# A layer with a state-space block and experts on eight cores: low-part passes, history copies and a convolution tap change engines, with a new order of work

## The chip, the cores and the metric

The kernel runs on the 8 cores of one Trainium2 chip, the same program on each. The metric is the device time in microseconds (us) of the slowest core, as the median of several runs. Each core has TensorE (PE in the profile, with PEld for weight loads), VectorE (DVE), ScalarE (ACT), GpSimd (POOL), and SyncE (SP), which issues the DMAs here. Each engine works through its own list of instructions in order, and waits on semaphores for the others.

## What is computed

One transformer-like layer over 4 sequences of 1024 tokens and 256 channels: a layer norm, then a state-space block and a mixture of experts side by side, both added to the input. Cut to what matters here:

```python
xn = _layernorm(x)
# state-space block
xBC = zxbcdt[..., D_SSM:D_SSM + CONV_DIM]              # 2560 channels = 20 blocks of 128
conv = causal_depthwise_conv(xBC, conv_w)              # K = 4 taps a channel
xBC = silu(conv + conv_b)
dt = softplus(dt + dt_bias)
states = associative_scan(combine, (exp(-dt * exp(A_log)), dt * x * B))
y = einsum(states, C) + D_param * x
y = group_norm(y * silu(z)) * norm_w @ W_out + b_out
# experts: one shared and 8 routed (top 2 of a softmax)
h = silu(x @ W_gate) * (x @ W_up) * routed_weight
out = x + y + h @ W_down
```

## The kernel before

Each core has half a sequence, 512 tokens ("own"). To start its scan with the right state, it also computes the convolution, the decay and the states of the 512 tokens before them ("previous"). The weights come in fp32 and are split on the chip into a high and a low fp16 part, so that three fp16 matmuls (`pairs`, lines 605 to 608) stand for one fp32 product.

There are two large stages. The first is written out by hand: the list `MAIN` (line 106) gives steps by name and number, and each engine's program walks that list and issues those of its own instructions that belong to a step, in that order. After it comes the scan: 32 steps over 4 chunks and 8 groups of heads, then the gates and the product with `w_out`.

Steps of the first stage that matter here:

- `feed p` and `conv p`: two blocks of 128 channels of the previous tokens (18 blocks, 9 pairs). TensorE projects a block into a PSUM bank (line 615). ScalarE evicts it twice (`conv_input`, line 1043): once into `u` (ring of 4, `RU`), and once, multiplied by the last tap, into `acc` (ring of 8, `RACC`). VectorE adds the other three taps (`conv_taps`, line 1530, one instruction on line 1539 for a tap of a block, two blocks in turn). `silu p` is ScalarE's in place in `acc` (line 1059), `turn p` transposes on TensorE and copies back, `states p` multiplies.
- `ends p`: GpSimd copies the last three columns of `u` into `hist` (`keep_ends`, line 1290); they start the own tokens' convolution.
- `own p`, `own conv p`, `own silu p`: the same for the own tokens (20 blocks, 10 pairs). GpSimd writes the three columns ahead of each block (`pad`, line 1295). ScalarE may refill a block of `u` once the taps of the block four places back are done, and one of `acc` once the silu of the block eight places back is done (`own_step`, line 1112).
- `experts n`: TensorE computes gate and up of one of 17 blocks of the hidden width and spreads the routing weights. ScalarE takes the gate with a silu. `inner n` on VectorE multiplies the two and the routing weight (lines 1636 and 1642; each reads one operand from PSUM). `hidden high n` on ScalarE and `hidden low n` on GpSimd (`inner_low`, line 1307) make the two fp16 parts, and `down n` multiplies them by `w_down`. `inner n` waits for `hidden low n-2`.
- `split`, `split low`: the split of one of four pieces of `w_gu` (WGU) or `w_down` (WDOWN): ScalarE scales the piece in place and rounds it, GpSimd subtracts (`split_low` on GpSimd, line 1264). `high`, `low`: ScalarE rounds with the scale folded in, and VectorE scales and subtracts in one instruction (line 1436). Before, WGU piece 0 alone goes the second way; the other seven go the first.
- `dt`: the softplus and decay of all 1024 tokens on VectorE, 16 short instructions in a chain (`steps_dt`, line 1512). `tail`, `take tail`, `tail decay`, `weigh b`: the decay up to the end of the previous tokens, put onto B. `sums`, `cum`, `take cum`: the decays of the own tokens.
- `three banks`: GpSimd spreads the carried state (line 1312), two instructions.

VectorE's `split_low` counts pieces of one weight with one semaphore (`s_lo`), so they are done in order. SP issues the loads; `w_down` goes behind the low splits of `w_x`, as it lands where `w_x` lay.

## Time and profile before

| | us |
|---|---|
| runs of the kernel before, median of 3 | 356.93 (356.77 to 357.65) |
| the profiled execution, its own time | 356.72 |
| span of its slowest core, 7, from its first to its last instruction | 354.8 |
| spans of the eight cores | 347.9 to 354.8 |
| granted TensorE clock of the cores, mean share | 0.935 to 0.961 |

All rows are of core 7 in that one execution; times in them count from the span's start. A busy time is the time in which an engine had an instruction under way; instructions of one engine overlap a little at their ends, so a group's mean times its count is more than its busy time. In a row in order of time, "x6" stands for six instructions merged, and the us are those of all six.

### The profile page before, as it was taken

The numbers are of one execution on the slowest core, as the hardware profiler recorded it, in microseconds if no ns is written. First come the engines' busy times: TensorE is split into PE (matmuls) and PEld (weight loads), VectorE is DVE, ScalarE is ACT, GpSimd is POOL, SyncE is SP. The second block draws the span as 40 slices with busy tenths as digits, with TensorE's granted clock in tenths as the row PEclk, the third lists the DMA queues.
The fourth block names the chain that finished last, engine by engine and source line by source line (L and its number), as shares of the span: only waits on it lengthen the run. The fifth ranks groups of instructions, "written<-read, shape, count | busy, mean of one in ns | idle before, by whom it ended". The sixth has DMA issues, their size and how long they took to land.

```text
span 354.8 us, 6296 instructions; the slowest of 8 cores (347.9 to 354.8 us)
## 1 busy us (share of the span) xinstructions
PE 301.3 (85%) x2423; PEld 196.0 (55%) x2423; DVE 267.5 (75%) x473; ACT 209.5 (59%) x381; POOL 126.4 (36%) x115
## 2 busy tenths in 40 slices
PE   0746996926989999997996889999797999999996
PEld 0614852515444555443442345999594878647785
DVE  2178299899897358999999954878999754785443
ACT  1276289824889996966784725547474366974000
POOL 2135502654521409564314315333543231333200
PEclk9966998975899999999999969999998999999999
DMA  7995330000000000010000027105510100000001
GB/s 182 329 333 165 106 147 0 0 1 2 0 0 3 2 0 3 3 59 0 2 0 1 0 61 267 49 14 118 181 32 0 31 25 9 2 0 1 0 2 59
DMA packets 8157, 19.41 MB, mean 55 GB/s; under 512 B 1024, under 2 KB 5728, under 8 KB 7232
## 3 DMA queue, kind: packets, MB, share of 16 engines
q1 hardware_dynamic: 8128, 19.01, 16.9%
q8 instruction: 19, 0.31, 0.4%
q14 instruction: 10, 0.08, 0.1%
HBM read 17.96 MB, written 1.05 MB: 54 GB/s over the span
## 4 chain that ended last, share of the span: by engine, by line
PE 41%; DVE 37%; DMA 7%; issue 6%; ACT 5%; SPq 2%; DVEq 0%; POOL 0%; ACTq 0%; POOLq 0%
DVE late L1539 12%; PE bank L990 8%; DMA xbc<-w_gu 7%; DVE arena L1539 6%; PE bank L606 4%; PE bank L608 4%; PE bank L607 4%; PE bank L850 4%; PE bank L839 3%; PE bank L656 2%; PE bank L811 2%; DVE arena L1636 2%; DVE gu_l L1796 2%; PE bank L793 1%; DVE xbc L1738 1%
## 5 line engine op out<-in xcount | busy, mean ns | idle before, releaser
L1539 DVE SCALAR_TENSOR_TENSOR arena<-arena,parm 128x512 f32<-128x512 f32 x45 | 36.3, 853 | 4.8 <-ACT arena L1049 3.8
L1539 DVE SCALAR_TENSOR_TENSOR late<-arena,parm,late 128x512 f32<-128x512 f32 x42 | 37.2, 932 | 1.9 <-ACT late L1049 1.9
L1189 ACT ACTIVATE late<-bank,da 128x128 f32<-128x128 f32 x64 | 17.6, 383 | 23.2 <-PE bank L802 23.2
L1048 ACT ACTIVATE arena<-bank,ev_bias,ev_scale 128x512 f32<-128x512 f32 x29 | 22.7, 781 | 12.9 <-PE bank L608 8.3
L606 PE MATMUL bank<-xh,gu_h 128*128 128x512 f16 (+1 forms) x68 | 28.4, 418 | 1.3 <-ACT arena L1049 0.7
L990 PE MATMUL bank<-gu_l,xbc 128*128 128x256 f32 x128 | 28.9, 386 | 0.0
L607 PE MATMUL bank<-xl,gu_h 128*128 128x512 f16 (+1 forms) x68 | 28.1, 413 | 0.0
L608 PE MATMUL bank<-xh,gu_l 128*128 128x512 f16 (+1 forms) x68 | 27.9, 410 | 0.0
L990 PEld LDWEIGHTS bank<-gu_l,xbc 128*128 128x128 f32 x128 | 24.6, 193 | 4.3 <-DVE wd_l L1769 0.8
L1738 DVE SCALAR_TENSOR_TENSOR xbc<-xbc,parm,bank 128x128 f32<-128x128 f32 x64 | 19.2, 341 | 9.9 <-PE bank L850 9.4
L1539 DVE SCALAR_TENSOR_TENSOR late<-late,parm 128x512 f32<-128x512 f32 x27 | 26.6, 986 | 0.0
L1769 DVE SCALAR_TENSOR_TENSOR wd_l<-bank,gv,wd_l 128x256 f32<-128x256 f32 x32 | 14.0, 479 | 14.3 <-PE bank L990 13.5
L1319 POOL TENSOR_TENSOR arena<-sc,cf 128x1024 f32<-128x1024 f32 x8 | 16.0, 2003 | 23.4 <-DVE sc L1716 15.5
L1310 POOL TENSOR_TENSOR arena<-arena 128x512 f16<-128x512 f32 (+1 forms) x9 | 12.7, 1410 | 32.4 <-ACT arena L1110 32.4
L839 PE MATMUL bank<-arena 128*128 128x128 f32 x128 | 19.1, 293 | 3.4 <-DVE arena L1647 2.4
L656 PE MATMUL bank<-xbc 128*128 128x128 bf16 (+1 forms) x110 | 10.6, 260 | 11.5 <-DMA xbc<-w_x 11.0
L1189 ACT ACTIVATE arena<-bank,da 128x128 f32<-128x128 f32 x64 | 17.9, 386 | 4.1 <-PE bank L802 4.1
L1636 DVE SCALAR_TENSOR_TENSOR arena<-bank,in_scale,arena 128x512 f32<-128x512 f32 (+1 forms) x17 | 12.6, 743 | 10.1 <-PE bank L608 6.2
L1310 POOL TENSOR_TENSOR late<-arena,late 128x512 f16<-128x512 f32 x8 | 11.5, 1437 | 22.6 <-ACT late L1110 22.6
L839 PEld LDWEIGHTS bank<-arena 128*128 128x128 f32 x128 | 16.7, 198 | 5.0 <-DVE arena L1647 2.9
L606 PE MATMUL bank<-late,wx_h 128*128 128x512 f16 (+1 forms) x40 | 14.8, 378 | 5.3 <-DVE wx_l L1439 4.9
L1360 POOL TENSOR_TENSOR arena<-arena 128x512 f32<-128x512 f32 x8 | 10.7, 1340 | 22.3 <-ACT arena L1177 19.9
(260 smaller groups left out, 839.3 us busy)
## 6 DMA issues: line engine op xcount, KB each, us to landing
xbc<-w_x SPq DMA_DIRECT2D x4, 640.0 KB, 10.7
xbc<-w_down SPq DMA_DIRECT2D x1, 2176.0 KB, 9.6
arena<-c_rows SPq DMA_DIRECT2D x32, 64.0 KB, 2.2
gu_h<-w_z SPq DMA_DIRECT2D x1, 2048.0 KB, 8.4
gu_l<-w_out SPq DMA_DIRECT2D x1, 2048.0 KB, 11.7
xbc<-w_gu SPq DMA_DIRECT2D x1, 1152.0 KB, 23.9
arena<-x SPq DMA_DIRECT2D x2, 512.0 KB, 8.5
xbc<-w_gu SPq DMA_DIRECT2D x1, 1024.0 KB, 15.1
```

The costliest lines, as they stand in the source:

```text
L606: mm(o, wh, rh, start=start, stop=False)
L607: mm(o, wh, rl, start=False, stop=False)
L608: return mm(o, wl, rh, start=False, stop=stop)
L656: last = mm(b[0:m, 0:m], w, w, start=i == 0 and k == 0, stop=i == PIECES[j] - 1 and k + P >= width, skip_group_check=True)
L839: mm(b[:, span(pr)], sbd[:, g, pr * P:(pr + 1) * P], crep[:, g, :], start=pr == 0, stop=False, skip_group_check=True)
L990: last = mm(b[:, j * D:(j + 1) * D], xbc[:, n, span(2 * k + j)], wo[:, n, :], start=n == 2 * g, stop=n == 2 * g + 1)
L1048: fn(u[n % RU][:, TAPS - 1:UW], b[:, :], ACT.Identity, bias=ev_bias[:, j:j + 1], scale=ev_scale[:, j:j + 1])
L1189: ins = fn(lb[s % 4][:, span(h)], b[:, span(h)], ACT.Exp, bias=da_own[:, q, 4 * g + h:4 * g + h + 1])
L1310: gp.tensor_tensor(hl[f % DOWN_LAG][0:m, :], hin[f % 2][0:m, :], hh[f % DOWN_LAG][0:m, :], ALU.subtract).then_inc(s_hl.sem, 1)
L1539: ins = v.scalar_tensor_tensor(a, uu[:, j:j + TT], w, a, ALU.mult, ALU.add)
L1636: v.scalar_tensor_tensor(h, b[0:m, :], in_scale[0:m, 0:1], gact[n % 2][0:m, :], ALU.mult, ALU.mult).then_inc(d_done.sem, 1)
L1738: ins = v.scalar_tensor_tensor(xx, xx, d_par[:, 2 * g + k:2 * g + k + 1], b[:, span(k)], ALU.mult, ALU.add)
```

## The change

Work changes engines:

- Last tap of the previous blocks: ScalarE evicts once (`tap=False`); VectorE makes all four taps, the last as a scalar multiply and add with `conv_w` and `conv_b` (`j == TAPS - 1`). The own blocks keep the tap on ScalarE (`first=False`, `tap=True`).
- The history copy goes from GpSimd (`keep_ends`, gone with its step `ends`) to VectorE, ahead of the taps.
- WGU pieces 1 to 3 and WDOWN pieces 1 to 3 go from `split` to `high` and `low`; WDOWN piece 0 alone is left to GpSimd. Each piece has its own semaphore, and WGU piece 2 comes ahead of piece 1.
- `acc` has 4 blocks where it had 8. The previous silus write into a new ring `xs` of 4, which the transposes read.
- `dt` is done in two halves: previous tokens (`dt 0`), then own tokens (`dt 1`), with a signal each.
- A new step `after` makes GpSimd wait for VectorE: for the previous taps, the own taps or an `inner` that it names.
- GpSimd's early splits of `w_x` wait for the norm of the own tokens (`s_xn`), which VectorE now does ahead of its second `w_x` split.
- The table `heads` is loaded later, over `xl_prev`, behind `w_down` and a wait for the last previous block.
- The scan's constants change: the Gram of `w_z` at step 1 instead of 5, its splits at 8, 11, 13, 15 instead of 8, 10, 11, 13, the norm of `w_out` at 17 instead of 15, the two transposed results at 1 and 31 instead of 5 and 21, the gates at 30 instead of 31.

```diff
-Z_GRAM_AT, Z_SCALE_AT, Z_SPLIT_AT = 5, 7, (8, 10, 11, 13)
+Z_GRAM_AT, Z_SCALE_AT, Z_SPLIT_AT = 1, 7, (8, 11, 13, 15)
-OUT_NORM_AT = 15
-TOTAL_AT = {5: 0, 21: 1}
+OUT_NORM_AT = 17
+TOTAL_AT = {1: 0, 31: 1}
...
 MAIN = [
...
+    ("feed", 0), ("conv", 0), ("tokens low", 1), ("tokens", 1), ("gram", WGU), ("norms", WGU), ("spread", WGU),
+    ("scale", WGU), ("high", (WGU, 0)), ("small", 0), ("take small", 0), ("largest", WGU), ("low", (WGU, 0)),
+    ("feed", 1), ("exp", 0), ("route", 0), ("feed", 2), ("silu", 0), ("experts", 0), ("inner", 0), ("high", (WGU, 1)),
+    ("hidden low", 0), ("high", (WGU, 2)), ("hidden high", 0), ("experts", 1), ("conv", 1), ("low", (WGU, 2)),
+    ("inner", 1), ("gram", WDOWN), ("low", (WGU, 1)), ("conv", 2), ("norms", WDOWN), ("hidden low", 1),
+    ("hidden high", 1), ("silu", 1), ("inner", 2), ("feed", 3), ("experts", 2), ("hidden high", 2), ("scale", WDOWN),
+    ("spread", WDOWN), ("turn", 0), ("split", (WDOWN, 0)), ("experts", 3), ("dt", 0), ("largest", WDOWN),
+    ("after", ("conv", 0)), ("hidden low", 2), ("inner", 3), ("conv", 3), ("high", (WDOWN, 1)), ("experts", 4),
+    ("feed", 4), ("tail decay", 0), ("hidden high", 3), ("inner", 4), ("tail", 0), ("take tail", 0), ("weigh b", 0),
+    ("low", (WDOWN, 1)), ("conv", 4), ("feed", 5), ("two banks", 0), ("conv", 5), ("turn", 1), ("high", (WDOWN, 2)),
+    ("silu", 2), ("experts", 5), ("inner", 5), ("silu", 3), ("high", (WDOWN, 3)), ("states", 1), ("hidden high", 4),
+    ("turn", 2), ("down", 0), ("down", 1), ("states", 2), ("conv", 6), ("hidden low", 3), ("after", ("inner", 4)),
+    ("split low", (WDOWN, 0)), ("hidden low", 4), ("after", ("inner", 6)), ("hidden low", 5), ("hidden low", 6),
+    ("turn", 3), ("silu", 4), ("feed", 6), ("turn", 4), ("states", 3), ("hidden high", 5), ("silu", 5), ("down", 2),
+    ("feed", 7), ("turn", 5), ("states", 4), ("experts", 6), ("conv", 7), ("inner", 6), ("feed", 8), ("silu", 6),
+    ("dt", 1), ("high", (WGU, 3)), ("silu", 7), ("experts", 7), ("inner", 7), ("conv", 8), ("states", 5),
+    ("hidden high", 6), ("down", 3), ("turn", 6), ("experts", 8), ("low", (WDOWN, 2)), ("inner", 8),
+    ("hidden low", 7), ("hidden high", 7), ("silu", 8), ("low", (WDOWN, 3)), ("down", 4), ("states", 6),
+    ("after", ("inner", 8)), ("own", 0), ("experts", 9), ("turn", 7), ("turn", 8), ("hidden high", 8), ("states", 7),
+    ("own conv", 0), ("inner", 9), ("states", 8), ("hidden low", 8), ("own", 1), ("state", 0), ("low", (WGU, 3)),
+    ("own conv", 1), ("own silu", 0), ("experts", 10), ("inner", 10), ("own", 2), ("after", ("inner", 9)),
+    ("down", 5), ("own conv", 2), ("down", 6), ("sums", 0), ("take sums", 0), ("own silu", 1), ("hidden high", 9),
+    ("hidden low", 9), ("down", 7), ("own", 3), ("after", ("inner", 10)), ("three banks", 0), ("hidden high", 10),
+    ("experts", 11), ("own silu", 2), ("hidden low", 10), ("own", 4), ("inner", 11), ("own conv", 3), ("own silu", 3),
+    ("cum", 0), ("take cum", 0), ("own conv", 4), ("hidden high", 11), ("own", 5), ("experts", 12), ("inner", 12),
+    ("own conv", 5), ("own silu", 4), ("own", 6), ("hidden low", 11), ("own conv", 6), ("experts", 13),
+    ("hidden high", 12), ("own silu", 5), ("down", 8), ("inner", 13), ("hidden low", 12), ("after", ("own conv", 4)),
+    ("own", 7), ("own conv", 7), ("own conv", 8), ("experts", 14), ("own silu", 6), ("own", 8), ("own silu", 7),
+    ("inner", 14), ("after", ("own conv", 7)), ("own", 9), ("down", 9), ("hidden low", 13), ("down", 10),
+    ("own conv", 9), ("hidden high", 13), ("own silu", 8), ("down", 11), ("down", 12), ("experts", 15),
+    ("own silu", 9), ("hidden high", 14), ("inner", 15), ("after", ("own conv", 9)), ("hidden low", 14),
+    ("hidden low", 15), ("experts", 16), ("inner", 16), ("hidden high", 15),
 ]
...
-                fn(u[n % RU][:, TAPS - 1:UW], b[:, :], ACT.Identity, bias=ev_bias[:, j:j + 1], scale=ev_scale[:, j:j + 1])
-                ins = fn(acc[n % RACC], b[:, :], ACT.Identity, bias=tap_bias[:, k:k + 1], scale=tap_scale[:, k:k + 1])
+                ins = fn(u[n % RU][:, TAPS - 1:UW], b[:, :], ACT.Identity, bias=ev_bias[:, j:j + 1], scale=ev_scale[:, j:j + 1])
+                if tap:
+                    ins = fn(acc[n % RU], b[:, :], ACT.Identity, bias=tap_bias[:, k:k + 1], scale=tap_scale[:, k:k + 1])
                 ins.then_inc(a_done.sem, 1)
...
             def own_step(p):
                 for n in pair(p, NCONV):
+                    if n >= RU:
+                        act.wait_ge(s_silu.sem, s_silu.at(n - RU))
                     if n == 0:
...
+                        act.wait_ge(s_tap, 1)
+                        act.wait_ge(s_psilu, NPREV)
+                    conv_input(("u", n), CONV_ORDER[n], n, tap=True)
...
+            pool.wait_ge(s_xn, 2)
             for i in range(LOW_X_ON_DVE, CHUNKS - 1):
                 split_low(WX, i, s_lo_x[i])
...
+            def after(what, p):
+
+                if what == "conv":
+                    pool.wait_ge(s_pconv, min(2 * p + 2, NPREV))
+                if what == "own conv":
+                    pool.wait_ge(s_conv.sem, s_conv.at(2 * p + 1))
+                if what == "inner":
+                    pool.wait_ge(d_done.sem, d_done.at(("bc", p)))
...
-                for j in range(TAPS - 1):
+                for j in [TAPS - 1] * first + list(range(TAPS - 1)):
...
+                        if j == TAPS - 1:
+                            ins = v.tensor_scalar(a, uu[:, j:j + TT], w, conv_b[:, k:k + 1], ALU.mult, ALU.add)
+                        else:
+                            ins = v.scalar_tensor_tensor(a, uu[:, j:j + TT], w, a, ALU.mult, ALU.add)
...
             def prev_conv(p):
                 for n in pair(p, NPREV):
                     dve.wait_ge(a_done.sem, a_done.at(("pu", n)))
+                    if n >= RU:
+                        dve.wait_ge(s_psilu, n - RU + 1)
+                    v.tensor_copy(hist[:, PREV_ORDER[n], :], u[n % RU][:, TT:UW])
```

## Rows read from the trace of the kernel before

**Rows 1.** The page, part 1: busy us, share of the span and instructions of each engine.
```profile
PE 301.3 (85%) x2423; PEld 196.0 (55%) x2423; DVE 267.5 (75%) x473; ACT 209.5 (59%) x381; POOL 126.4 (36%) x115
```

**Rows 2.** The page, part 4: the chain that ended last, shares by line.
```profile
DVE late L1539 12%; PE bank L990 8%; DMA xbc<-w_gu 7%; DVE arena L1539 6%; PE bank L606 4%; PE bank L608 4%; PE bank L607 4%; PE bank L850 4%; PE bank L839 3%; PE bank L656 2%; PE bank L811 2%; DVE arena L1636 2%; DVE gu_l L1796 2%; PE bank L793 1%; DVE xbc L1738 1%
```

**Rows 3.** Busy us of each engine (instructions) in four stretches; clock; DMA.
```profile
47.73:203.76 156.03, 133.06 (x894) 66.99 (x892) 139.02 (x198) 118.00 (x174) 64.32 (x61) 0.93 0.02 6
47.70:91.20 43.50, 30.69 (x158) 17.06 (x157) 40.59 (x68) 28.61 (x35) 18.20 (x13) 0.77 0.01 5
91.20:139.00 47.80, 45.23 (x381) 23.47 (x380) 34.43 (x53) 42.74 (x63) 16.14 (x21) 0.99 0.00 1
139.00:203.80 64.80, 57.17 (x359) 26.46 (x357) 64.07 (x79) 46.72 (x78) 30.02 (x28) 1.00 0.02 9
```

**Rows 4.** VectorE by line, 47.7 to 203.8: count | busy us, mean ns | idle before <-releaser.
```profile
L1539 DVE SCALAR_TENSOR_TENSOR late<-arena,parm,late 128x512 f32<-128x512 f32 x42 | 37.2, 932 | 1.9 <-ACT late L1049 1.9
...
L1539 DVE SCALAR_TENSOR_TENSOR arena<-arena,parm 128x512 f32<-128x512 f32 x39 | 32.3, 870 | 4.8 <-ACT arena L1049 3.8 <-ACT late L1049 1.0
...
L1539 DVE SCALAR_TENSOR_TENSOR late<-late,parm 128x512 f32<-128x512 f32 x27 | 26.6, 986 | 0.0
...
L1636 DVE SCALAR_TENSOR_TENSOR arena<-bank,in_scale,arena 128x512 f32<-128x512 f32 x15 | 11.2, 744 | 6.0 <-issue 3.9 <-PE bank L608 2.1
...
L1515 DVE TENSOR_SCALAR late<-late 128x256 f32<-128x256 f32 x1 | 4.1, 4106 | 0.0
...
L1679 DVE TENSOR_SCALAR neg_a<-neg_a 128x32 f32<-128x32 f32 x1 | 3.2, 3220 | 0.0
```

**Rows 5.** VectorE in order of time: start, us, line, operation, count.
```profile
8.37 1.38 DVE L1471 TENSOR_SCALAR arena<-arena,mv,rstd 128x256 f32<-128x256 f32 x4 [1.21 <-POOL rstd L1272]
...
85.29 1.65 DVE L1539 SCALAR_TENSOR_TENSOR late<-arena,parm,late 128x512 f32<-128x512 f32 x1
...
88.18 2.73 DVE L1539 SCALAR_TENSOR_TENSOR late<-late,parm 128x512 f32<-128x512 f32 x1
...
93.87 4.88 DVE L1588 TENSOR_TENSOR arena<-bank,w_end 128x512 f32<-128x512 f32 x8
...
100.11 4.06 DVE L1539 SCALAR_TENSOR_TENSOR arena<-arena,parm 128x512 f32<-128x512 f32 x6
...
131.58 4.96 DVE L1539 SCALAR_TENSOR_TENSOR arena<-arena,parm 128x512 f32<-128x512 f32 x6 [3.81 <-ACT arena L1049]
...
154.78 2.38 DVE L1539 SCALAR_TENSOR_TENSOR late<-late,parm 128x512 f32<-128x512 f32 x1
...
198.51 5.86 DVE L1539 SCALAR_TENSOR_TENSOR late<-arena,parm,late 128x512 f32<-128x512 f32 x6
```

**Rows 6.** GpSimd in order of time: start, us, line, operation, count.
```profile
84.79 1.60 POOL L1310 TENSOR_TENSOR late<-arena,late 128x512 f16<-128x512 f32 x1 [9.01 <-ACT late L1110]
...
96.56 1.16 POOL L1310 TENSOR_TENSOR late<-arena,late 128x512 f16<-128x512 f32 x1
...
154.29 4.63 POOL L1319 TENSOR_TENSOR arena<-sc,cf 128x1024 f32<-128x1024 f32 x2 [1.92 <-DVE sc L1609]
```

**Rows 7.** VectorE's groups by line, 47.7 to 203.8 us, and the first low split.
```profile
L1439 DVE SCALAR_TENSOR_TENSOR gu_l<-xbc,up_s,gu_h 128x2048 f16<-128x2048 f32 x1 | 2.3, 2347 | 0.0
...
L1521 DVE SCALAR_TENSOR_TENSOR late<-late 128x256 f32<-128x256 f32 x6 | 2.5, 425 | 0.2
...
L1519 DVE TENSOR_SCALAR late<-late 128x256 f32<-128x256 f32 x1 | 0.3, 294 | 0.0
...
L1582 DVE TENSOR_TENSOR w_end<-w_end,dt 128x128 f32<-128x128 f32 x1 | 0.3, 284 | 0.0
```

**Rows 8.** ScalarE's groups by line, 47.7 to 203.8 us.
```profile
L1049 ACT ACTIVATE late<-bank,late 128x512 f32<-128x512 f32 x23 | 18.1, 787 | 0.0
...
L1103 ACT ACTIVATE xbc<-late 128x512 f32<-128x512 f32 x12 | 7.3, 633 | 6.1 <-DVE late L1539 6.1
```

**Rows 9.** VectorE in order of time: the pass that ends the experts.
```profile
219.12 1.53 DVE L1705 TENSOR_SCALAR out_t<-bank,out_scale,parm 128x512 f32<-128x512 f32 x2 [4.57 <-PE bank L608]
```

More of the change, by code:

```diff
@@ L53 @@
 RA = 3
-EARLY_MORE = 4096 + 184
+EARLY_MORE = 4096
 CB = 5
@@ L106 @@
 MAIN = [
-    ("tokens low", 1), ("feed", 0), ("conv", 0), ("tokens", 1), ("gram", WGU), ("norms", WGU), ("spread", WGU),
-    ("scale", WGU), ("small", 0), ("take small", 0), ("largest", WGU), ("ends", 0), ("high", (WGU, 0)), ("exp", 0),
-    ("feed", 1), ("feed", 2), ("low", (WGU, 0)), ("route", 0), ("gram", WDOWN), ("experts", 0), ("silu", 0),
-    ("conv", 1), ("norms", WDOWN), ("inner", 0), ("ends", 1), ("conv", 2), ("split", (WGU, 1)), ("hidden high", 0),
-    ("silu", 1), ("experts", 1), ("inner", 1), ("turn", 0), ("spread", WDOWN), ("split", (WGU, 2)),
@@ L112 @@
-    ("hidden high", 1), ("experts", 2), ("feed", 3), ("scale", WDOWN), ("hidden low", 0), ("ends", 2),
-    ("largest", WDOWN), ("split low", (WGU, 1)), ("dt", 0), ("inner", 2), ("feed", 4), ("hidden high", 2),
-    ("turn", 1), ("split", (WDOWN, 0)), ("split low", (WGU, 2)), ("hidden low", 1), ("hidden low", 2), ("ends", 3),
-    ("split low", (WDOWN, 0)), ("conv", 3), ("tail", 0), ("take tail", 0), ("experts", 3), ("inner", 3),
-    ("two banks", 0), ("tail decay", 0), ("split low", (WDOWN, 1)), ("hidden low", 3), ("ends", 4), ("hidden low", 4),
@@ L122 @@
-    ("ends", 7), ("split low", (WDOWN, 2)), ("ends", 8), ("hidden low", 6), ("experts", 7), ("split", (WGU, 3)),
-    ("inner", 7), ("conv", 7), ("down", 3), ("states", 4), ("down", 4), ("turn", 5), ("silu", 6), ("feed", 8),
-    ("turn", 6), ("states", 5), ("hidden high", 6), ("experts", 8), ("conv", 8), ("inner", 8), ("own", 0),
-    ("silu", 7), ("experts", 9), ("states", 6), ("own conv", 0), ("turn", 7), ("silu", 8), ("own conv", 1),
-    ("inner", 9), ("own", 1), ("split low", (WGU, 3)), ("hidden high", 7), ("states", 7), ("own silu", 0),
@@ L127 @@
-    ("hidden high", 8), ("turn", 8), ("down", 5), ("split low", (WDOWN, 3)), ("state", 0), ("own conv", 2),
-    ("hidden low", 7), ("own", 2), ("hidden high", 9), ("own silu", 1), ("down", 6), ("states", 8), ("own", 3),
-    ("three banks", 0), ("hidden low", 8), ("hidden low", 9), ("experts", 10), ("inner", 10), ("own silu", 2),
-    ("own", 4), ("own conv", 3), ("inner", 11), ("own conv", 4), ("hidden high", 10), ("experts", 11), ("own", 5),
-    ("own", 6), ("hidden low", 10), ("own conv", 5), ("own silu", 3), ("down", 7), ("experts", 12), ("down", 8),
@@ L132 @@
-    ("inner", 12), ("sums", 0), ("take sums", 0), ("own", 7), ("own silu", 4), ("hidden high", 11), ("own silu", 5),
-    ("hidden high", 12), ("own", 8), ("down", 9), ("hidden low", 11), ("own conv", 6), ("experts", 13),
-    ("hidden low", 12), ("own conv", 7), ("inner", 13), ("own conv", 8), ("experts", 14), ("own", 9), ("own silu", 6),
-    ("inner", 14), ("hidden high", 13), ("own silu", 7), ("hidden low", 13), ("cum", 0), ("down", 10),
-    ("own conv", 9), ("take cum", 0), ("hidden low", 14), ("down", 11), ("down", 12), ("own silu", 8),
```

136 lines of the change are left out of this document (55 added, 81 removed).

## The prediction, made before the changed kernel was run

> **What bounds the kernel now.** The page's head first: on the slowest core VectorE is busy for 75% of the span, TensorE for 85% [rows 1], so no one engine bounds the whole. The chain that ended last says where each does: VectorE's convolution passes (L1539) alone are 18% of it, and the rest is mostly TensorE in the scan [rows 2]. Cut into stages: from the start of routing (47.73) to the end of the previous and own convolutions (203.76) VectorE works 139.0 of 156.0 us. Inside that, 47.7 to 91.2 and 139.0 to 203.8 are VectorE's (40.6 of 43.5, 64.1 of 64.8), while between them TensorE has 45.2 of 47.8 and VectorE idles 13.4 [rows 3]. The change works in this stage, so I count VectorE's time there: 139.0 busy and 17.0 idle.
>
> What lies in the 139.0? One undisturbed set of six passes takes 4.06 us: 0.745 for one, 0.663 apart, as they overlap [rows 5]. The 108 passes of the stage have means of 932, 870 and 986 ns by tile [rows 4], so they carry 42x0.187 + 39x0.125 + 27x0.241 = 19.2 us too much. The two scalar passes of the dt step, 3.22 and 4.11 us [rows 4] against 0.18 and 0.29 for such shapes undisturbed (the 256-wide one is in [rows 7]; 0.18 is an estimate from it), carry 6.9 more. That is **26.1 us**, all of it beside a GpSimd pass: at 85.29 a pass takes 1.65 while GpSimd's hidden-low pass runs from 84.79, and at 154.78 one takes 2.38 beside the state spread of 154.29 [rows 5, 6]. By cause: seven low-split passes of GpSimd run here, and they cost 6.9 in dt and, as at 88.18 (2.73), 6.1 in three convolution passes; the two spreads 3.3; and 11 of the 15 hidden-low passes 0.9 each, 9.8 (a set with one such collision reads 4.96, with two 5.86 as at 198.51 [rows 5]). VectorE passes that read one operand from PSUM do not suffer: a hidden-low pass at 96.56 keeps its 1.16 beside the weighting of b (eight passes in 4.88) [rows 5, 6], and inner passes keep 744 ns in all 15 [rows 4].
>
> **The change, part by part** (VectorE, in this stage).
> - Six low splits come over from GpSimd, fused. The row for 2048 wide is 2.35 [rows 7], 2.27 apart: two of these, one of 2304 wide (2.55) and three of 1088 (1.2): +10.7.
> - The last tap of the 16 blocks that are left of the previous half. No row has a 512-wide scalar pass from SBUF. Below: the four 256-wide ones with two per-partition operands, 1.38 for four, 0.33 apart [rows 5]; above: the 0.663 of the three-operand pass. At 256 wide the scalar form takes 294 ns where the three-operand form takes 425 [rows 7], so I stay nearer to the lower end, 0.47: +7.5 (5.3 to 10.6).
> - 16 history copies of three columns, between nothing (under another pass's tail) and the 0.28 of a 128-wide pass [rows 7]; they lie near the lower end, 0.08: +1.3 (0 to 4.5).
> - dt cut in two halves of 128 columns, each of 16 passes in a chain: 2x16 at about 0.32 apart, from the 284 ns row, against 16 at 0.45, from the 425 ns row [rows 7]: +3.0.
> - The pass that takes the cumulated decays moves ahead of the end; it reads PSUM like an inner pass of 744 ns [rows 4]: +0.6.
> Sum of additions: 23.1 (19.6 to 29.4).
> - Contention: the split price of 13.0 goes, since the one split left on GpSimd is released behind inner 4, where VectorE enters the 4.9 us weighting of b. The spreads stay beside the third pair of own taps: 3.3. Of the 15 hidden-low passes I followed each by its place: 3, 8, 11 and 14 fall under PSUM passes, 6 and 10 half, nine (0, 1, 2, 4, 5, 7, 9, 12, 13) still start where VectorE has an SBUF pass next: about 8.5; pads 0.7. So 12.5 stay (4 to 17.5) and 13.6 go. The waits named in the new order don't all help: the one for inner 6 releases a pass into the dt half, the one for own pair 7 into own pair 8. Behind each such wait on GpSimd stand pads and later hidden-low passes, and VectorE's inner pass waits for the hidden-low pass two blocks back; by the order that pass is never the last to come.
> - Idle: 13.4 of the 17.0 lie where TensorE sets the pace. VectorE now has 18.6 us of work between inner 5 and 7 where it had 10.9 (four passes of taps and the copy, two pairs, two inners and dt), and TensorE's next blocks are ready when it gets there; I leave 4.5.
> VectorE's stage: 139.0 + 23.1 - 13.6 + 4.5 = 153.0 against 156.0: **-3.0**.
>
> What the price of a collision is decides 8.5 of this. The row: the VectorE pass loses 0.9 and the GpSimd pass itself is longer, 1.60 against 1.16 [rows 5, 6], so both pay each time. The Trainium skill, SBUF — State Buffer, "Who interferes with whom", has it as a lock that the first to start holds for its whole instruction while the other blocks. Read so that only the later one pays, half of the nine would cost VectorE nothing and the sum would be 4 us lower; the trace has the price at 0.9 in every collision here, and I keep that.
>
> ScalarE loses 16 tap evictions here (787 ns [rows 8], 0.665 apart: 10.6) and six scaling copies; it isn't the bound (118.0 busy of 156.0 [rows 3]), so this gives nothing by itself. GpSimd loses six splits and 18 copies, also nothing by itself: 64.3 of 156.0 [rows 3]. On SP, the heads table moves behind w_down and a wait for the last previous block; the queue's next transfer waits for own silus far later, and the table is read first at the end of the stage: nothing, and if that cover went, one transfer. GpSimd's early splits wait for the own tokens' norm; w_down stands behind them and its Gram now comes two blocks later: nothing.
>
> The end of the stage: from the last own taps to the out_t pass at 219.12 [rows 9] it takes 14.8 now. Taking the decays is no longer in it, nor is the first turn of x, but the last expert block, its inner, its hidden passes and four down blocks stay: -1.2 (0 to -3). The scan keeps its work; TensorE is busy throughout most of it, and moving its Gram, splits and gates by a few steps takes nothing from TensorE: 0 (-2 to +2).
>
> Sum: 356.7 (the profiled execution's own time; its span is 354.8) - 4.2 = **352.5**. That execution is 0.2 below the median of 356.9, so the two starts can't be told apart.
>
> **Rivals.**
> - Passes really kept out. If all hidden-low passes meet PSUM reads as at 96.56, only spreads and pads stay, 4 instead of 12.5: 344.0. For it: the waits; against it: nine places in the order.
> - No change in contention: each of the 15 hidden-low passes is released into an SBUF pass. 17.5 instead of 12.5: 357.5, no change. That is also how the change would fail to do what it says.
> - Slower, by the ring of accumulators, now four blocks where it was eight. In the own half ScalarE may evict pair p+2 only after the silu of pair p, and that after its taps. Two silus of 633 ns take 1.2 and four evictions of 787 ns, 0.665 apart, about 2.7 [rows 8], with a gate and a hidden-high pass queued between them about 1.2, and some 0.3 of signals: 5.3. VectorE has one pair and one inner meanwhile: 4.06 + 1.45 = 5.5. From 5.5 on it loses the difference in each of eight pairs; 1.2 us each is 9.6: 362.1. Before, the silu was not in this loop. For it: a margin of 0.2; against it: ScalarE is freed of 20 us.
> - Slower, by saturation: the 13.4 idle is TensorE's [rows 3] and stays, while VectorE's stretches on either side grow by most of 23.1. Idle 13.5 instead of 4.5: 361.5. The Trainium skill, Perfetto Trace Analysis, "Optimizing Scalar/DVE Operations", advises taking work off a saturated VectorE, which is the opposite of this change; 64.1 of 64.8 us shows it saturated.
>
> **How the numbers follow.** Forecast 0.48, with its own range from 348 to 356 (tap price, copies, collisions); kept out 0.15; no change in contention 0.12; ring 0.14; saturation 0.11. A measurement here can tell 0.3%, 1.1 us. Faster: 0.15 and nearly all of the forecast, 0.60; same: 0.12 and the forecast's upper edge, 0.16; slower: the last two less a little, 0.24. The range 344 to 360 takes in the kept-out case and the smaller halves of the slow ones, and leaves about 2 in 10 out.
>
> **What would show it.** The tap passes' mean falls from 0.93 to about 0.83 with GpSimd's split rows gone; dt's first passes are at 0.3; a new 512-wide scalar row of about 0.55 x18; VectorE busy near 148 of 153 us from routing to the last own taps; the idle before inner passes around 109 to 139 gone. Idle of VectorE behind evictions in the own pairs would show the ring; idle behind TensorE in the previous half, saturation. I am wrong if that stage isn't shorter by 1 to 6 us, or if the scan moves by more than 2.

## The result, and the profile after

The changed kernel takes 354.94 us in the median of six runs where the kernel before takes 357.02. Two of the six, in which the cores of one die had a lower granted clock and a longer time, are left out of its range, 353.94 to 355.09, and such runs are left out of the ratios and ranges below too. The ratio is 0.9925 with a 95% interval of 0.9901 to 0.9950. On another chip the same kernel came to 0.9885 (0.983 to 0.9939). It is faster by about 1%, and not in the way that the sum had it: the forecast was 4.2 us less, and the two medians are 2.1 apart. The execution profiled takes 354.05 us, its span on the slowest core, now core 0, is 352.2.

The page, part 1, answers to [rows 1]:

```profile
PE 302.3 (86%) x2423; PEld 195.9 (56%) x2423; DVE 276.0 (78%) x531; ACT 189.6 (54%) x357; POOL 103.6 (29%) x91
```

VectorE has 8.5 us more to do, ScalarE 20 and GpSimd 23 less. Four marks cut the span: VectorE's first routing pass, the end of the last own tap, the first out_t pass, the end. Each stretch in us, on the slowest core and over all eight:

| | to the route | to the last own tap | to out_t | to the end | span |
|---|---|---|---|---|---|
| before, core 7 | 47.7 | 156.6 | 14.8 | 135.7 | 354.8 |
| before, all | 45.2 to 47.7 | 155.9 to 156.6 | 12.0 (five), 14.7 to 14.8 (three) | 134.3 to 136.8 | |
| after, core 0 | 52.9 | 151.9 | 11.5 | 136.0 | 352.2 |
| after, all | 49.8 to 54.2 | 151.2 to 152.3 | 11.5 | 132.2 to 136.1 | |

So the startup lost 5 us from slowest core to slowest core (2.1 to 8.8 core by core, 6.5 in the mean), which stood in the prediction as nothing, and all else together gained more than was forecast. The 136.0 at the end is of cores 0 to 3, with a clock of 0.95 to 0.97 in that stretch, where core 4 has 0.98 and needs 132.9; in a second profile of this kernel all eight cores need 132.2 to 133.4.

Windows of core 0 (stretch, us, then PE, PEld, DVE, ACT, POOL busy, clock, DMA), which answer to [rows 3]:

```profile
0.00:47.80 47.80, 23.38 (x171) 19.08 (x172) 25.50 (x61) 16.41 (x18) 15.38 (x21) 0.85 0.73 230
52.85:204.80 151.95, 133.95 (x898) 66.77 (x896) 145.58 (x253) 99.79 (x151) 39.65 (x38) 0.95 0.02 6
204.80:216.30 11.50, 10.67 (x68) 5.90 (x69) 5.20 (x9) 7.12 (x16) 6.68 (x6) 1.00 0.57 134
216.30:352.20 135.90, 129.25 (x1271) 102.09 (x1269) 95.42 (x201) 64.29 (x168) 41.89 (x26) 0.95 0.15 44
```

In the second line VectorE works 145.6 of 152.0 us and idles 6.4. Before, the window of [rows 3] stops at 203.76, 0.6 us short of the end of the last tap (204.37); to there VectorE worked 139.6 of 156.6 us and idled 17.0. Its groups by line in that stretch answer to [rows 4] (in this kernel the tap passes are L1536, the new fourth taps L1534, the history copies L1549, the low splits L1432):

```profile
L1536 DVE SCALAR_TENSOR_TENSOR arena<-arena,parm 128x512 f32<-128x512 f32 x81 | 61.9, 809 | 0.7 <-POOL arena L1288 0.7
L1536 DVE SCALAR_TENSOR_TENSOR late<-late,parm 128x512 f32<-128x512 f32 x27 | 20.1, 745 | 0.0
...
L1534 DVE TENSOR_SCALAR arena<-arena,parm 128x512 f32<-128x512 f32 x12 | 6.1, 539 | 0.0
...
L1432 DVE SCALAR_TENSOR_TENSOR wd_l<-xbc,up_s,wd_h 128x1088 f16<-128x1088 f32 x3 | 4.0, 1343 | 0.0
...
L1549 DVE COPY hist<-arena 128x3 f32<-128x3 f32 x12 | 3.5, 322 | 0.0
```

The tap passes carry 81 x (809 - 745) ns = 5.2 us too much where they carried 19.2, the copies 12 x (322 - 160) ns = 1.9, a dt pass and the three-way splits of the cumulated decays 2.7: 9.8 us of contention, that is, of VectorE passes lasting longer than the same pass does undisturbed. It is 8.9 to 9.8 by the same count on all cores, and was 26.1.

Where the startup's 5 us went stands in three short stretches, in order of time: VectorE, GpSimd, TensorE.

```profile
26.89 1.55 DVE L1432 SCALAR_TENSOR_TENSOR wx_l<-xbc,up_s,wx_h 128x1280 f16<-128x1280 f32 x1
28.36 2.65 DVE L1549 COPY hist<-arena 128x3 f32<-128x3 f32 x2
30.92 2.70 DVE L1534 TENSOR_SCALAR arena<-arena,parm 128x512 f32<-128x512 f32 x2
33.54 6.42 DVE L1536 SCALAR_TENSOR_TENSOR arena<-arena,parm 128x512 f32<-128x512 f32 x6
39.88 0.28 DVE L1408 TENSOR_TENSOR late<-bank,cf 128x128 f32<-128x128 f32 x1
```

```profile
27.06 3.85 POOL L1257 TENSOR_TENSOR wx_l<-xbc,wx_h 128x1280 f16<-128x1280 f32 x1 [1.50 <-DVE arena L1464]
30.87 2.47 POOL L1268 TENSOR_TENSOR xl<-arena,xh 128x512 f16<-128x512 f32 x2
33.30 2.80 POOL L1257 TENSOR_TENSOR wx_l<-xbc,wx_h 128x1280 f16<-128x1280 f32 x1
```

```profile
34.11 1.19 PE L655 MATMUL bank<-xbc 128*128 128x128 bf16 x18
40.22 0.79 PE L666 MATMUL bank<-late,one 128*128 128x128 f32 x2 [4.92 <-DVE late L1408]
40.81 6.89 PE L642 MATMUL bank<-wsm,arena 128*128 128x41 f32 x32
```

GpSimd's split waited for the norm (1.50), and from 27.06 to 36.10 GpSimd has one pass behind another. Convolution 0, which VectorE starts at 28.36, meets all of them: 11.6 us for ten instructions that take 5.1 undisturbed. The norms of the gate weights (L1408) stand behind it on VectorE, though their Gram products were done at 35.3; TensorE waits 4.92 for them, and its 32 small products then take 6.89 us, which take 3.66 where TensorE has hardly waited (below). The route comes 5 us late.

### The profile page after: what moved, and what is told of

It is laid out like the page before. It is cut to its first block, busy times and chain, and to the rows that moved or that the text cites. A ratio compares the mean times of both kernels' runs of the same rounds, so it can differ in the third digit from the quotient of the medians.

```text
span 352.2 us, 6324 instructions; the slowest of 8 cores (345.3 to 352.2 us)
## 1 busy us (share of the span) xinstructions
PE 302.3 (86%) x2423; PEld 195.9 (56%) x2423; DVE 276.0 (78%) x531; ACT 189.6 (54%) x357; POOL 103.6 (29%) x91
## 4 chain that ended last, share of the span: by engine, by line
PE 49%; DVE 36%; issue 5%; ACT 5%; DMA 3%; POOL 1%; SPq 0%; DVEq 0%; ACTq 0%; POOLq 0%
DVE arena L1536 12%; PE bank L989 9%; PE bank L605 6%; PE bank L607 6%; PE bank L606 6%; DVE late L1536 4%; PE bank L849 3%; PE bank L838 3%; DMA xbc<-w_x 3%; DVE arena L1636 2%; DVE arena L1534 2%; PE bank L810 2%; PE bank L642 2%; DVE hist L1549 2%; PE bank L800 2%
## 5 line engine op out<-in xcount | busy, mean ns | idle before, releaser
L1536 DVE SCALAR_TENSOR_TENSOR arena<-arena,parm 128x512 f32<-128x512 f32 x87 | 68.3, 832 | 0.7 <-POOL arena L1288 0.7
L1294 POOL TENSOR_TENSOR arena<-arena 128x512 f16<-128x512 f32 (+1 forms) x9 | 14.8, 1650 | 73.5 <-ACT arena L1106 55.4
L1047 ACT ACTIVATE arena<-bank,ev_bias,ev_scale 128x512 f32<-128x512 f32 x29 | 22.4, 775 | 19.3 <-PE bank L607 18.9
L989 PE MATMUL bank<-gu_l,xbc 128*128 128x256 f32 x128 | 30.7, 404 | 0.0
L989 PEld LDWEIGHTS bank<-gu_l,xbc 128*128 128x128 f32 x128 | 25.8, 203 | 5.0 <-issue 1.0
L655 PE MATMUL bank<-xbc 128*128 128x128 bf16 (+1 forms) x110 | 9.4, 241 | 13.7 <-DMA xbc<-w_x 11.1
L1536 DVE SCALAR_TENSOR_TENSOR late<-late,parm 128x512 f32<-128x512 f32 x27 | 20.1, 745 | 0.0
L1353 POOL TENSOR_TENSOR arena<-arena 128x512 f32<-128x512 f32 x8 | 11.5, 1436 | 24.0 <-ACT arena L1167 20.7
L838 PE MATMUL bank<-arena 128*128 128x128 f32 x128 | 17.8, 282 | 0.0
L1294 POOL TENSOR_TENSOR late<-arena,late 128x512 f16<-128x512 f32 x8 | 9.4, 1178 | 28.2 <-ACT late L1106 28.2
L801 PE MATMUL bank<-cumb,cb 96*128 96x128 bf16 x128 | 17.4, 223 | 0.0
L800 PE MATMUL bank<-cb 128*128 128x128 bf16 x128 | 17.4, 223 | 0.0
## 6 DMA issues: line engine op xcount, KB each, us to landing
gu_h<-w_z SPq DMA_DIRECT2D x1, 2048.0 KB, 10.6
```

Source lines behind the costliest of these rows:

```text
L800: mm(b[:, span(h)], identb, maskneg, start=True, stop=False, skip_group_check=True)
L801: last = mm(b[:, span(h)], sel[H][:, 4 * g + h:4 * g + h + 1].broadcast_to([96, P]), cumb[:, span(q)], start=False, stop=True, skip_group_ ...
L838: mm(b[:, span(pr)], sbd[:, g, pr * P:(pr + 1) * P], crep[:, g, :], start=pr == 0, stop=False, skip_group_check=True)
L989: last = mm(b[:, j * D:(j + 1) * D], xbc[:, n, span(2 * k + j)], wo[:, n, :], start=n == 2 * g, stop=n == 2 * g + 1)
L1047: ins = fn(u[n % RU][:, TAPS - 1:UW], b[:, :], ACT.Identity, bias=ev_bias[:, j:j + 1], scale=ev_scale[:, j:j + 1])
L1294: gp.tensor_tensor(hl[f % DOWN_LAG][0:m, :], hin[f % 2][0:m, :], hh[f % DOWN_LAG][0:m, :], ALU.subtract).then_inc(s_hl.sem, 1)
```

## The experiments

Comparisons are with the kernel before on the same chip. "The stretch" is from the route to the last own tap.

**The startup undone.** Both startup edits are taken back:

```diff
-            pool.wait_ge(s_xn, 2)
...
-            token_norm(1)
             for i in range(1, LOW_X_ON_DVE):
                 split_low(WX, i, s_lo_x[i])
+            token_norm(1)
```

> The changed kernel with the two startup edits taken back: the own tokens' norm stands behind the second w_x split on VectorE again, and GpSimd's w_x splits no longer wait for that norm. Theory (start collides): the change gained 4.5 us between the route and the last own taps and lost about 5 us ahead of the route, because the earlier norm lets convolution 0 start at 28.4 us, under GpSimd's w_x splits, where its eight passes and two copies take 11.6 us instead of about 5.3, and the norms of the gate weights wait behind it. Then here convolution 0 starts at 30 us or later and takes 5 to 7 us, the route starts at 45 to 48.5 us on every core instead of 49.8 to 54.2, and the time is 349 to 350.5 us. Rival (the fourth taps and history copies alone make the start late, whichever norm comes first): route still at 50 or later, time 353 to 354.5. Rival (the start is given back later, in the wait for TensorE): route early, time within 0.7 of 354.2.

345.6 to 346.2 us, ratio 0.9762 (0.970 to 0.9823). The route starts at 45.9 to 47.9 on all cores, the small products take 3.7 to 4.3 us, and the stretch stays at 151.1 to 152.3. That is about 4 us better than I had expected; 3 of them are the end stretch, which is shorter than in the execution that I had taken as a base (132.3 to 133.1 on six cores).

**Convolution 0 behind the norms**, with both startup edits kept:

```diff
-    ("feed", 0), ("conv", 0), ("tokens low", 1), ...
-    ... ("small", 0), ("take small", 0), ...
+    ("feed", 0), ("tokens low", 1), ...
+    ... ("small", 0), ("conv", 0), ("take small", 0), ...
```

> The changed kernel with one entry of the order moved: VectorE does convolution 0 behind the norms, scales and small products of the gate weights instead of ahead of them; both startup edits stay. Theory (start collides): the norms run as soon as the Gram products are done, near 35.5 us instead of 39.9; convolution 0 falls behind GpSimd's last w_x split and into the wait for the small products, its eight passes and two copies take 5 to 6.5 us, the route starts at 45 to 48 us, and the time is 349 to 351 us. Rival (the small products' slow clock is not from TensorE's wait for the norms): norms early, the 32 small products still 6 us or more, route at 48 to 50, time 351.5 to 353.5. Rival (given back later): route early, time within 0.7 of 354.2.

347.1 and 348.4 us, ratio 0.9812 (0.9732 to 0.9892). The norms start with the end of the Gram products on every core (34.7 to 37.5), convolution 0 takes 5.1 us, the small products 3.7. TensorE, core 0:

```profile
35.01 0.49 PE L666 MATMUL bank<-late,one 128*128 128x128 f32 x2 [0.45 <-DVE late L1408]
35.34 3.66 PE L642 MATMUL bank<-wsm,arena 128*128 128x41 f32 x32
```

The windows of the small products, in the changed kernel and here, both core 0:

```profile
40.81:47.70 6.89, 6.89 (x34) 6.83 (x34) 1.19 (x7) 2.00 (x1) 0.55 (x1) 0.50 0.51 164
...
35.34:39.00 3.66, 3.66 (x35) 3.60 (x34) 2.63 (x12) 1.74 (x1) 0.55 (x1) 0.99 0.78 224
```

The granted clock is 0.50 (1.2 GHz) after 4.92 us of idle TensorE and 0.99 (2.4 GHz) after 0.45, so the 6.89 was the price of that idle time, not of the products. The route is at 47.0 to 49.8, later than expected, as convolution 0 now delays the take of the small products by 3.6.

**GpSimd's nine waits taken out.** The step `after` does nothing.

> The changed kernel without GpSimd's nine added waits that hold its passes behind VectorE's (the order and all else stay). Theory (the waits are part of what keeps passes apart): the excess of VectorE's taps, copies and splits over their free durations between the route and the last own taps, 9 to 10 us now, rises to 12 to 16, part of it falls into VectorE's 6.4 us of idle time there, and the time is 1.5 to 5 us longer, 355.5 to 359. Rival (the order and the moved splits do all of it, the waits nothing): excess within 1 us of 9.5 and time within 0.7 of 354.2. Rival (the waits cost more than they save, as hidden lows come late): time 352 to 353.5.

351.4 to 355.1, ratio 0.9955 (0.9919 to 0.9991). The excess is 9.8 us on all cores by the count above, the stretch 151.6 to 151.7. My theory falls: the waits keep no passes apart that the order and the moved splits don't, and the ratio, whose interval overlaps those of the changed kernel, shows neither a cost nor a gain of them.

**The wait alone taken out.** Only the line with `s_xn` goes; the norm stays ahead of the second split.

> The changed kernel with only GpSimd's wait for the own tokens' norm taken out of the startup; on VectorE the norm stays ahead of the second w_x split. Theory (the wait is what packs GpSimd's passes into convolution 0): GpSimd's first w_x split starts at about 26 us, under the norm, which then ends at about 30 instead of 27; the second VectorE split and convolution 0 come behind it, the x_low passes come at 33 and later, two of convolution 0's instructions at most are held, the norms of the gate weights start at the end of the Gram products, the small products take 3.7 to 4.5 us, the route starts at 46 to 48.5 us, time 345.5 to 348.5. Rival (the order on VectorE is what does it): convolution 0 is still held for 4 us or more in sum, route at 50 or later, time 352 to 355. Rival (half and half): route at 48 to 50, time 348 to 351.

345.65 and 346.17 us, beside 351.4 and 351.8 of the unedited changed kernel on that chip: the same gain as with both undone, so in this kernel the wait is what costs, and VectorE's new order nothing. VectorE and GpSimd, core 0:

```profile
25.53 3.66 DVE L1463 TENSOR_SCALAR arena<-arena,mv,rstd 128x256 f32<-128x256 f32 x4 [1.14 <-POOL rstd L1262]
29.12 1.54 DVE L1431 SCALAR_TENSOR_TENSOR wx_l<-xbc,up_s,wx_h 128x1280 f16<-128x1280 f32 x1
30.58 0.22 DVE L1548 COPY hist<-arena 128x3 f32<-128x3 f32 x2
30.72 0.99 DVE L1533 TENSOR_SCALAR arena<-arena,parm 128x512 f32<-128x512 f32 x2
31.64 4.05 DVE L1535 SCALAR_TENSOR_TENSOR arena<-arena,parm 128x512 f32<-128x512 f32 x6
37.57 0.29 DVE L1407 TENSOR_TENSOR late<-bank,cf 128x128 f32<-128x128 f32 x1 [1.88 <-PE bank L655]
```

```profile
25.47 2.61 POOL L1257 TENSOR_TENSOR wx_l<-xbc,wx_h 128x1280 f16<-128x1280 f32 x1
32.49 5.34 POOL L1268 TENSOR_TENSOR xl<-arena,xh 128x512 f16<-128x512 f32 x2 [4.41 <-ACT arena L1033]
37.80 2.61 POOL L1257 TENSOR_TENSOR wx_l<-xbc,wx_h 128x1280 f16<-128x1280 f32 x1
```

The norm pays for the early split (3.66 instead of 1.38, as before the change), and that is all: convolution 0 runs undisturbed in 5.1 us, and it is GpSimd that waits for it (5.34 for two passes of 1.15). VectorE waits for the Gram products again.

**The changed kernel again**, as the base on the chip of the last run and the two that follow.

> The changed kernel once more, with nothing edited, as the point of comparison for the other three on the same chip. From what the first runs showed: the route starts at 50 to 54 us, the stretch from there to the last own taps is 151 to 152.5 us on every core, and from the output token block to the end it is 132 to 133.5 us on undisturbed cores. Time 352 to 355 us, ratio to before 0.99 to 0.997.

351.4 and 351.8, ratio 0.9885 (0.983 to 0.9939). Route 50.5 to 53.7, stretch 151.6 to 152.2, end 132.2 to 133.4 on all cores. I had the time a little too long.

**Six low splits back on GpSimd.** In the order, `("high", p)` and `("low", p)` become `("split", p)` and `("split low", p)` for pieces 1 to 3 of WGU and WDOWN.

> The changed kernel with six low splits of expert weights (gate and up weights 1 to 3, down weights 1 to 3) back on GpSimd, each at its place in the order, ScalarE scaling those pieces in place first. VectorE loses 2 x 2.35 + 2.61 + 3 x 1.34 = 11.3 us of work between route and last own taps; GpSimd gains some 19.5 us of passes there. Theory (a GpSimd pass stops VectorE for most of its length): the excess of VectorE's instructions over their free durations rises from 9 to 10 us by 9 to 15, and with hidden lows queued behind the splits there is some idle, so that the stretch is 150 to 156 us instead of 152 and the time within 3 us of the changed kernel, on the longer side if anything. Rival (moving the splits was a bad trade): excess rises by less than 7, the stretch is 145 to 148 us and the time 4 to 7 us shorter. Rival (the splits were most of the collisions): excess rises by 15 or more, time over 4 us longer.

365.4 to 366.0, ratio 1.028 (1.0244 to 1.0316): 14 us longer than the changed kernel. The window of the stretch, and what VectorE waits for in it (us in total, times, longest), core 0:

```profile
53.00:218.50 165.50, 136.75 (x898) 68.49 (x896) 146.59 (x247) 109.22 (x157) 56.38 (x44) 0.92 0.02 5
```

```profile
DVE arena L1636 <- ACT arena L1122: 4.0, 3, 1.9
DVE arena L1536 <- ACT arena L1049: 3.4, 2, 2.3
DVE hist L1549 <- ACT late L1066: 3.2, 2, 2.8
DVE arena L1536 <- ACT late L1049: 2.4, 1, 2.4
```

VectorE's busy time did not fall by the 11 us of the splits, it rose by 1.0: contention took 11 to 12, in the range expected (by the count above it is 20.8, after 9.8). What I missed is 12.5 us more of idle time (18.9 against 6.4), most of it behind ScalarE, which is 9.4 us busier. With the splits back, both contention and idle time are near those of the kernel before (26.1 and 17.0), so it is the six splits that carry most of both gains. How much of that is ScalarE's own scaling and how much hidden lows queued on GpSimd behind 4 us splits was not separated.

**The last tap back on ScalarE.** Evictions of a pair wait for the Silu of the pair two before, and five steps of the order are moved for it:

```diff
+                    if n == 0:
+                        act.wait_ge(s_tap, 1)
...
+                        act.wait_ge(s_psilu, n - RU + 1)
-                    conv_input(("pu", n), PREV_ORDER[n], n)
+                    conv_input(("pu", n), PREV_ORDER[n], n, tap=True)
...
-                    conv_taps([(PREV_ORDER[n], n) for n in pair(p, NPREV)], s_pconv)
+                    conv_taps([(PREV_ORDER[n], n) for n in pair(p, NPREV)], s_pconv, first=False)
```

> The changed kernel with the last tap of the previous blocks' convolutions back on ScalarE, as a second eviction into the accumulator; as there are four accumulators, the evictions of a pair now wait for the Silu of the pair two before, and three Silus, one turn and the second pair's Silu are moved ahead of evictions in the order to allow it. VectorE loses 14 instructions of 0.46 us (6.4 us) between the route and the last own taps and 1 us before; ScalarE gains about 11 us there. Theory (VectorE bounds the stretch and ScalarE has a third of it free): the stretch shrinks from 152 to 146 to 150 us, less than the full 6.4 as some evictions come late, and the time by 2 to 6 us. Rival (what the tap on VectorE buys is the looser coupling): VectorE's idle time rises by 6 us or more, the stretch stays at 152 or above, time the same or longer. Rival (no coupling at all): stretch 145 to 146.

345.1 and 346.4, ratio 0.9721 (0.9663 to 0.978): 6 us less than the changed kernel. The stretch is 144.8 to 146.4. Its window on core 2:

```profile
53.70:199.40 145.70, 129.60 (x895) 65.94 (x893) 137.65 (x237) 108.44 (x165) 38.18 (x38) 0.98 0.02 6
```

VectorE is 7.9 us less busy than on core 0 above (16 taps, 0.455 apart, are 7.3; I had counted 14), and its idle time grows by 1.7 only. So the fourth tap on VectorE was paid nearly in full, and ScalarE had the room. The route is still at 50.4 to 53.7, as the startup wait is still in.

**That order alone**, the taps left on VectorE:

> The changed kernel with only the order of the run that put the tap on ScalarE (three Silus, a turn and the second pair's Silu ahead of evictions), the taps staying on VectorE. Theory (it was the tap that gained): the stretch from route to last own taps is 151 to 152.5 us as in the changed kernel, time 351 to 354. Rival (the order was what gained): stretch 145 to 147, time 345 to 347.

351.1 to 352.7, ratio 0.9907 (0.9873 to 0.9941); stretch 151.2 on every core. It was the tap.

**The scan's constants put back** in the changed kernel, and then **put alone** into the kernel before (the lines at the head of the diff, and with them the steps of two z inputs and of the gates):

> The changed kernel with the nine constants of the scan (which step takes the z weights' Gram products and splits, the output norms, the totals, the gates and one of the z inputs) put back to those of before. Theory (the constants move work that is hidden beside TensorE's scan): from the output token block to the end 132 to 136 us as now on each die, time within 0.7 of 354.2. Rival (the new constants shorten the scan): 1 to 2 us longer on every core, 355 to 356.5. Rival (they lengthen it, as the 135.9 to 136.1 on cores 0 to 3 against 134.3 to 134.8 before would say if the clock were not the cause): 1 to 1.5 us shorter on cores 0 to 3, 352.5 to 353.3.

> The kernel before with the nine constants of the scan set as in the changed kernel, and nothing else. Theory (the constants shorten the scan by some 2 us on every core, as the run with them put back showed 134.3 to 134.9 against 132.2 to 133.4): from the output token block to the end 132 to 133 us on undisturbed cores, ratio to before 0.993 to 0.996. Rival (the difference came from elsewhere, such as where the stage before ends): 134.3 to 135 us there, ratio 0.998 to 1.002.

The first takes 352.8 to 355.0, ratio 0.9978 (0.9928 to 1.0027), its last stretch 134.3 to 135.8 us where the new constants have 132.2 to 133.4. The second takes 352.0 to 353.6, ratio 0.9939 (0.9911 to 0.9968), last stretch 132.1 to 133.0. Two us come from these constants alone. Windows of the kernel before and of it with the new constants, both core 0, counted 40 us from the start of that stretch:

```profile
254.50:264.50 10.00, 10.00 (x110) 8.08 (x108) 10.00 (x18) 7.19 (x25) 5.96 (x5) 1.00 0.16 29
264.50:274.50 10.00, 7.22 (x109) 5.79 (x108) 9.51 (x25) 1.47 (x5) 1.01 (x2) 0.83 0.15 25
```

```profile
255.50:265.50 10.00, 7.99 (x86) 6.21 (x86) 10.00 (x18) 5.84 (x18) 6.18 (x4) 0.91 0.13 27
265.50:275.50 10.00, 10.00 (x143) 7.71 (x141) 9.39 (x26) 4.96 (x13) 2.07 (x2) 0.92 0.13 28
```

VectorE is nearly full here (third figure: 10.00, then 9.5 and 9.4), and TensorE waits 2.8 us for it before and 2.0 with the new constants; in the 10 us ahead of these (busy 8.03 and 8.97) it is 2.0 and 1.0. Three of the four splits of the z weights, 1.41 us each, stand between 246 and 260 before; the new constants set them further apart. The longest wait before, 2.4 us, is for the VectorE pass that stands behind the last of them and 16 passes for the output weights (6.93 us in one row). Which of the constants brings the gain was not separated.

**Both costs undone**: the wait out and the tap on ScalarE.

> The changed kernel with both edits that the runs found to cost time taken back: GpSimd's wait for the own tokens' norm is out, and the last tap of the previous blocks is on ScalarE (with the order of Silus and evictions that this needs). Theory (the two are in different stretches and add): route at 45 to 48 us as without the wait, 144.5 to 147 us to the last own taps, 11.5 to the output token block, 132 to 133.5 to the end: 338 to 341.5 us, ratio to before 0.95 to 0.96. Rival (one eats the other, as ScalarE's second evictions stand ahead of exp in the startup): route at 48 to 50, 341.5 to 345. Rival (TensorE now bounds the stretch): route early but the stretch 149 or more, 343 to 346.

343.8 to 345.4, ratio 0.9708 (0.9683 to 0.9734): nearest to the first rival. The stretch is 144.8 to 146.5, but the route is at 47.8 to 53.3. Without two taps in front of it convolution 0 meets GpSimd again, core 0:

```profile
31.06 8.23 DVE L1538 SCALAR_TENSOR_TENSOR arena<-arena,parm 128x512 f32<-128x512 f32 x6
```

```profile
32.26 2.79 POOL L1271 TENSOR_TENSOR xl<-arena,xh 128x512 f16<-128x512 f32 x2 [3.84 <-ACT arena L1033]
35.01 3.06 POOL L1260 TENSOR_TENSOR wx_l<-xbc,wx_h 128x1280 f16<-128x1280 f32 x1
```

The six taps take 8.23 instead of 4.05, and here GpSimd pays 0.5 a pass at most. On five cores the exponentials, behind four evictions, come about 2 us late as well. So the two gains of 6 us don't add up: by the ratios this kernel is within 0.2% of the one with the tap alone undone (0.9721), though the wait is out.

**No split left on GpSimd in the startup**, and the exponentials first:

```diff
-LOW_X_ON_DVE = 2
+LOW_X_ON_DVE = 4
...
-    ("feed", 1), ("exp", 0), ("route", 0), ...
+    ("exp", 0), ("feed", 1), ("route", 0), ...
...
-            for i in range(LOW_X_ON_DVE, CHUNKS - 1):
-                split_low(WX, i, s_lo_x[i])
...
-                    split_low(WX, CHUNKS - 1, s_lo_x[CHUNKS - 1])
```

> The kernel of the run with both edits undone (no wait for the norm, last tap of the previous blocks on ScalarE), with all four low splits of w_x on VectorE (none left on GpSimd, and ScalarE scales none of those pieces in place) and the exponentials ahead of the second pair's evictions on ScalarE. In the run before, two taps of convolution 0 still met GpSimd's x_low pass and its last w_x split and the norms of the gate weights started at 37.5 to 39.5 us, and on some cores the exponentials stood behind four evictions. Theory (what is left over in the startup are those passes and that order): VectorE has two splits of 1.55 us more and convolution 0 meets only the two x_low passes (1.15 us each), it ends at 35.5 to 38 us, the norms start at the end of the Gram products or at most 1 us behind, the small products take 3.7 to 4.5 us, the route starts at 45.5 to 48 us on every core, the rest is 144.5 to 146.5, 11.5 and 132.3 as before: 337 to 340 us, ratio to before 0.948 to 0.957. Rival (the two splits on VectorE push convolution 0 past the Gram products): norms at 38.5 or later, small products over 5 us, route at 49 to 53, 341.5 to 345, as in the run before. Rival (the earlier scaled pieces let the evictions and the Gram products come earlier too): route before 45, under 337.

341.2 to 343.2, ratio 0.9622 (0.9592 to 0.9652), the fastest kernel here: 13 us below the kernel before and, by the ratios, 9 to 11 below the changed one. It misses its expectation by 2 us. On every core convolution 0 still meets the x_low passes (its six taps take 5.0). On core 1 it ends at 37.45 where the Gram products end at 34.7, the small products take 6.9 and the route starts at 49.4; elsewhere it is at 46.3 to 47.9. The stretch is 147.0 to 147.5, about 1.5 longer, with one us more of idle time behind ScalarE's gates.

## Why the prediction came out as it did

The number, 352.5, is 2.4 below the measured median and the sign is right; but that is luck in part, as it is a sum of errors that offset each other, one of them the size of the whole forecast. On the slowest cores the startup came out at +5.1 us (0 forecast), the stretch from the route to the last own tap at -4.7 (-3.0), its end at -3.3 (-1.2) and the scan at +0.3 (0): -2.6 of span in place of -4.2.

- **Startup, costed at nothing: the step that failed.** It cost 5.1 us (47.73 to 52.85). I had asked what the wait for the norm holds up on the queues (w_down) and not which VectorE work GpSimd's passes would be pushed under. The clue stood in the prediction's own price: a collision costs VectorE most of the GpSimd pass, and these passes are 2.6 us long. And I had counted VectorE's time from the route on only, so that convolution 0, which had grown from six instructions to ten, was in no term. Taking the wait out gives it all back (route at 45.1 to 47.9), moving convolution 0 most of it.
- **Additions, 23.1.** Close: splits 2.34 + 2.35 + 2.61 + 3 x 1.34 = 11.3 less 0.08 of overlap each, 10.8 (10.7); taps 16 x 0.455 = 7.3 (7.5); copies 16 x 0.07 = 1.1 (1.3); the take of the decays 0.6 (0.6). The two halves of dt cost 2.5 (3.0): 10.1 without their contention where the whole took 7.6. That is 22.3, and 139.6 + 22.3 - 16.3 = 145.6 is VectorE's busy time.
- **Contention, 12.5 left.** 9.8 left: 16.3 went instead of 13.6. Of the nine hidden-low passes that I named, six cost VectorE something on core 0 (five on some cores), and the two that I had by half cost it in full: 7.3 where I had 8.5. The spreads cost 2.5 (3.3), the pads nothing (0.7). The nine waits have no part in it.
- **Idle, 4.5.** 6.4. It did fall from 17.0, so the rival of saturation is out; VectorE waits for no eviction in the own pairs, so the rival of the ring is out; "kept out" is out with ten collisions left on core 0, and "no change in contention" with 9.8 instead of 17.5.
- **End of the stage, -1.2.** -3.3 on core 7, and -0.5 on cores that were at 12.0. The work that left was worth 0.5, and the rest is the clock, which was in no term. TensorE in order of time before, on cores 7, 0 and 1; the windows around these rows; and the window of core 0 after:

```profile
205.02 1.97 PE L811 MATMUL bank<-cf,xbc 128*128 128x128 f32 x8 [2.70 <-DVE cumb L1454]
...
203.19 1.31 PE L811 MATMUL bank<-cf,xbc 128*128 128x128 f32 x8 [1.37 <-DVE cumb L1454]
...
202.17 1.31 PE L811 MATMUL bank<-cf,xbc 128*128 128x128 f32 x8 [2.70 <-DVE cumb L1454]
```

```profile
204.00:208.00 4.00, 2.98 (x11) 2.11 (x12) 3.60 (x6) 1.00 (x2) 0.00 (x0) 0.55 0.24 65
...
202.50:206.50 4.00, 3.31 (x18) 1.95 (x19) 3.18 (x6) 1.18 (x2) 0.00 (x0) 1.00 0.26 67
...
202.17:206.17 4.00, 4.00 (x21) 2.18 (x21) 2.49 (x4) 1.21 (x3) 0.00 (x0) 1.00 0.25 63
```

```profile
204.80:208.80 4.00, 3.20 (x17) 1.77 (x17) 2.54 (x4) 2.27 (x4) 1.16 (x1) 1.00 0.45 75
```

  Before, TensorE waited for the take of the decays, 2.70 us on six cores and 1.37 on two. On three of the six, core 7 among them, the granted clock was near the lower level, 1.2 GHz, behind it (0.55 in the window of core 7); on the other three, as on core 1, it stayed at 2.4 (1.00) behind the same wait. What tells them apart is open. With that take moved forward core 0 has no wait above 1.1 us there, and all eight cores keep the full clock.
- **Scan, 0 within 2.** The constants give -2.1 to -2.2, just beyond the 2 by which the prediction would call itself wrong; on the slowest core of this execution its lower clock took that back (+0.3). "TensorE is busy throughout most of it" was too coarse: where it isn't, VectorE is full, and that is where the splits were.
- **ScalarE's relief gives nothing by itself.** Nothing speaks against it, and it makes the fourth tap on VectorE a loss: 6 us, as the run with it on ScalarE shows. The Trainium skill, Perfetto Trace Analysis, "Optimizing Scalar/DVE Operations", says that offloading work to ScalarE may make sense where VectorE is saturated. The runs agree: VectorE worked 145.6 of 152.0 us and ScalarE 99.8, and the offload brought nearly its full price.

What made the change faster, then: contention (-16.3), idle time (-10.6), the constants (-2) and the take moved forward (-0.5 to -3.3), against 22.3 us of added work, 5.1 in the startup and, on the slowest core of this execution, some 2.4 of lower clock in the scan. The history copies, the halves of dt and the rest of the new order were not tried alone.

## What to carry to other kernels

When a pass moves or gets a new wait on an engine that contends with another, place it in the other's time line and price the collision, in the startup too, and not only in the stage that the change is about. Ask of each part of a change separately whether it pays: here the splits on VectorE did, the tap and the startup wait cost 6 us each when one of them is taken out (6 to 8 with both out, by the ratios), and GpSimd's nine waits did nothing that shows. A short wait of TensorE is paid twice where the clock falls behind it.
